# A transformer layer on one core: the first stages in another order, and the last rows normalised by two engines

**Profile.** How to read it: one execution, slowest core, us unless ns; L and a number is a source line. 1 busy time by engine, 2 the same in 40 slices (tenths; PEclk the granted TensorE clock), 3 DMA queues, 4 the chain that set the end, 5 groups by cost and what they waited for, 6 DMA issues and landing times.

```text
span 1646.7 us, 36680 instructions
## 1 busy us (share of the span) xinstructions
PE 1598.4 (97%) x13686; PEld 693.7 (42%) x13686; DVE 1362.5 (83%) x1414; ACT 1250.3 (76%) x2325; POOL 418.1 (25%) x470
## 2 busy tenths in 40 slices
PE   5989999999999999999999999999999999999998
PEld 3534433444434443344434444344434444344327
DVE  7778888987899789997899879997899879997805
ACT  5546777877787778877787877877787877887893
POOL 8545133035002330025002330025002330024101
PEclk9989999999999999999999999999999999999999
DMA  6711121201001010100102010100101010100000
GB/s 172 138 49 44 61 59 52 47 2 18 17 2 33 2 27 9 34 2 5 30 2 34 2 27 8 34 2 2 33 2 34 2 21 15 34 2 1 2 15 26
DMA packets 34126, 45.34 MB, mean 28 GB/s; under 512 B 5108, under 2 KB 20868, under 8 KB 33940
## 3 DMA queue, kind: packets, MB, share of 16 engines
q1 hardware_dynamic: 33952, 43.00, 11.6%
HBM read 27.68 MB, written 14.68 MB: 26 GB/s over the span
## 4 chain that ended last, share of the span: by engine, by line
PE 91%; DVE 3%; ACT 3%; issue 2%; POOL 1%; DMA 0%; SPq 0%; ACTq 0%; DVEq 0%; POOLq 0%
PE bank L486 33%; PE bank L466 27%; PE wide L447 11%; PE bank L575 6%; PE bank L583 3%; PE bank L425 2%; ACT ring L1053 2%; PE bank L551 2%; DVE maxes L764 2%; PE bank L496 1%; PE bank L413 1%; PE bank L537 1%; POOL ring L1204 1%; PE wide L583 1%; PE bank L457 0%
## 5 line engine op out<-in xcount | busy, mean ns | idle before, releaser
L764 DVE TENSOR_REDUCE maxes<-wide 128x2 f32<-128x1024 f32 x1024 | 1236.0, 1225 | 145.8 <-PE wide L447 145.0
L1053 ACT ACTIVATE ring<-bank 128x512 f32<-128x512 f32 x2010 | 1089.7, 596 | 247.6 <-PE bank L466 147.2
L466 PE MATMUL bank<-queries,keys 50*128 50x512 f32 x2010 | 737.9, 446 | 11.2 <-ACT ring L1053 8.4
L447 PE MATMUL wide<-keys,queries 48*128 48x512 f32 x2048 | 733.5, 447 | 5.5 <-DVE maxes L764 5.5
L486 PE MATMUL bank<-ring,values 128*17 128x256 f32 x7936 | 635.3, 392 | 4.3 <-ACT ring L1053 4.3
L466 PEld LDWEIGHTS bank<-queries,keys 50*128 50x128 f32 x2010 | 304.5, 185 | 448.5 <-ACT ring L1053 324.5
L447 PEld LDWEIGHTS wide<-keys,queries 48*128 48x128 f32 x2048 | 298.2, 185 | 21.0 <-issue 20.9
L486 PEld LDWEIGHTS bank<-ring,values 128*17 128x17 f32 x7936 | 131.5, 95 | 343.9 <-issue 203.6
L1245 POOL TENSOR_SCALAR mparts<-maxs 128x16 fp32r<-128x16 f32 x32 | 6.9, 217 | 466.2 <-DVE maxs L772 466.2
L1323 POOL TENSOR_TENSOR relu<-relu 128x512 f32<-128x512 f32 x56 | 58.4, 1042 | 188.9 <-ACT relu L1108 188.9
L1327 POOL TENSOR_TENSOR hidden<-relu,hidden 128x512 fp32r<-128x512 f32 x56 | 71.9, 1284 | 4.7
(11 more groups left out here) (140 smaller groups left out, 881.0 us busy)
## 6 DMA issues: line engine op xcount, KB each, us to landing
queries<-q_parts SPq DMA_DIRECT2D x96, 128.0 KB, 4.2
q_parts<-xT_lo SPq DMA_DIRECT2D x30, 256.0 KB, 2.0
x<-x SPq DMA_DIRECT2D x7, 512.0 KB, 5.8
out<-x SPq DMA_DIRECT2D x14, 256.0 KB, 2.2
keys<-k_parts SPq DMA_DIRECT2D x24, 128.0 KB, 4.8
ring<-x SPq DMA_DIRECT2D x2, 1024.0 KB, 6.5
x_slice<-x SPq DMA_DIRECT2D x2, 1024.0 KB, 11.2
queries<-mrows SPq DMA_DIRECT2D x128, 4.0 KB
```

What stands on the lines that cost most here:

```text
L447: ins = e.matmul(bank[:, half * BANK:(half + 1) * BANK], queries[rows, b % SLOTS, gp, q * P:(q + 1) * P], keys[rows, b % NG * GP + gp, at ...
L466: e.matmul(bank, keys[rows, b % NG * GP + g // 2, kt * P:(kt + 1) * P], queries[rows, b % SLOTS, g // 2, :]).then_inc(s_score, 1)
L764: e.tensor_reduce(maxes[:, b % 2, q, 2 * gp:2 * gp + 2, at], wide[n % 2][:, :].rearrange("p (j n) -> p j n", j=2), AX_X, ALU.max) \
L1053: e.activation(probs[n % RING], banks[USE["s", n][0]], ACT.Exp).then_inc(s_exp, 1)
```

**Old kernel.**

| what | value |
|---|---|
| median of 3 runs | 1650.99 us (1647.19 to 1652.17) |
| the profiled execution | 1648.53 us, its span 1646.7 us |
| TensorE matmuls (PE) | 1598.4 us busy, 97% of the span |
| VectorE (DVE) | 1362.5 us, 83% |
| ScalarE (ACT) | 1250.3 us, 76% |
| GpSimd (POOL) | 418.1 us, 25% |

**Computes.**

```python
def attn(x):                                    # x: layernormed, (1, 4096, 256)
    q = x @ q_w.T + q_b
    xd = conv(x, conv_w, stride=2, width 3, one filter per channel) + conv_b
    k, v = xd @ k_w.T + k_b, xd @ v_w.T + v_b   # 2048 rows
    att = softmax(einsum('bhnd,bhmd->bhnm', q, k) / sqrt(16))
    return einsum('bhnm,bhmd->bhnd', att, v) @ out_w.T + out_b
def ffn(x):
    h = bitlinear(x, w_fc) + gate * (x @ v.T @ fast_b.T @ u.T)
    r = maximum(h, 0.0)
    return bitlinear(r * r, w_proj)
x = x + attn(layernorm(x))
x = x + ffn(layernorm(x))
```

**Modification.**

- Loads: the first slice comes in two loads of 512 tokens, with the identity between them; then the query weights, slice 1, the convolution's and the key weights, slice 2, the value weights, slice 3. The one semaphore of the constants becomes four.
- Slice 0: statistics and the reciprocal roots by halves; VectorE normalises tiles 0, 2, 4, 6 and ScalarE 1, 3, 5, 7. Before, GpSimd had the even ones. In slice 1 ScalarE takes six of eight tiles and GpSimd two.
- Order: the value products of slice 0 follow its keys; the first of slice 1 comes before the keys of slice 3. ScalarE, VectorE and GpSimd have their calls in a matching order.
- Projection: its two parts, with their layer norm, stand in two steps of the loop instead of one. For the chunks 0 to 6 GpSimd, not VectorE, adds the epsilon to the variance.
- End: of each half of the last rows VectorE normalises one tile and ScalarE the other; the last products with the upper part of the hidden values are issued before those with the lower part, whose semaphore is waited for between them.

```diff
-        prologue = [*turns[0], ("q", 0), *turns[1], *key_uses[0], *sel_uses[0], *turns[2], *key_uses[1],
-                    *sel_uses[1], *turns[3], *key_uses[2], *sel_uses[2], *key_uses[3], *sel_uses[3],
-                    *value_uses[0], *value_uses[1], *value_uses[2], ("place", 0), *value_uses[3], ("low",)]
+        prologue = [*turns[0], ("q", 0), *turns[1], *key_uses[0], *sel_uses[0], *value_uses[0], *turns[2], *key_uses[1],
+                    *sel_uses[1], *turns[3], *key_uses[2], *sel_uses[2], value_uses[1][0], *key_uses[3], *sel_uses[3],
+                    value_uses[1][1], *value_uses[2], ("place", 0), *value_uses[3], ("low",)]
+
+        ACT_TILES = ((1, 3, 5, 7), (0, 1, 3, 4, 5, 7), (1, 3, 5, 7), (1, 3, 5, 7))
+        DVE_TILES = ((0, 2, 4, 6), (), (), ())
+        POOL_TILES = ((), (2, 6), (0, 2, 4, 6), (0, 2, 4, 6))
         for key in prologue:
...
-        TAIL_GROUPS = ((0, 1), (2, 3), (), (5, 6), (7, 8), (9, 10), (11, 12), (13, 14), (15,), (16,))
+        TAIL_GROUPS = ((0, 1), (2,), (3,), (5, 6), (7, 8), (9, 10), (11, 12), (13, 14), (15,), (16,))
...
         def norm_group(c, h):
-            return NSC + 2 * c + h
...
+            return NSC + 1 + 2 * c + h
+
+        def guarded_by_gpsimd(group):
+            return norm_group(0, 0) <= group < norm_group(LAST, 0)
...
             def turn_half(s, h):
-                e.wait_ge(s_const, 9 * 16)
-                e.wait_ge(s_xn_act, (s * ST + (h + 1) * QT) // 2)
-                e.wait_ge(s_xn_pool, (s * ST + (h + 1) * QT) // 2)
+                e.wait_ge(s_ident, 16)
+                e.wait_ge(s_xn_act, normalised(ACT_TILES, s, h))
+                if s == 0:
+                    e.wait_ge(s_xn_dve, normalised(DVE_TILES, s, h))
+                else:
+                    e.wait_ge(s_xn_pool, normalised(POOL_TILES, s, h))
...
             def values_of(s, pair):
                 i, bank = lend(("v", s, pair))
+                if s == 0 and pair == 0:
+                    e.wait_ge(s_vw, 2 * 16)
...
             def turn_x2(c, h):
                 key = ("tx", c, h)
                 at_bank = lend(key)
-                e.wait_ge(s_rows2, QT * c + HT * (h + 1))
+                if c == LAST:
+                    e.wait_ge(s_rows2, QT * c + h + 1)
+                    e.wait_ge(s_rows2_late, h + 1)
+                else:
+                    e.wait_ge(s_rows2, QT * c + HT * (h + 1))
...
@@ -615,13 +640,16 @@
             keys_of(0, 0)
             keys_of(0, 1)
             place_keys(0)
+            for pair in range(2):
+                values_of(0, pair)
             for h in range(2):
                 turn_half(2, h)
-                early = max_scores(early, early + 4)
+            early = max_scores(early, early + 4)
             for c in range(KC):
                 keys_of(1, c)
                 early = max_scores(early, early + 4)
             place_keys(1)
+            early = max_scores(early, early + 4)
             for h in range(2):
                 turn_half(3, h)
                 early = max_scores(early, early + 4)
@@ -629,15 +657,16 @@
                 keys_of(2, c)
                 early = max_scores(early, early + 4)
             place_keys(2)
+            values_of(1, 0)
             for c in range(KC):
                 keys_of(3, c)
+                early = max_scores(early, early + 8 - 4 * c)
+            place_keys(3)
+            early = max_scores(early, early + 4)
+            for s, pair in ((1, 1), (2, 0), (2, 1)):
+                values_of(s, pair)
                 early = max_scores(early, early + 4)
-            place_keys(3)
-            for s in range(3):
-                for pair in range(2):
-                    values_of(s, pair)
-                    early = max_scores(early, early + 4)
-            early = max_scores(early, early + 4)
+            early = max_scores(early, 2 * BLOCK_UNITS)
             place_max(0)
...
-                if f >= LATE_LAG:
+                if LATE_LAG <= f < FT + LATE_LAG - 1:
                     e.wait_ge(s_lower_late, f - LATE_LAG + 1)
                     for q in range(QT):
-                        i = USE["n", LAST, q][0]
-                        ins = narrow(LAST, q, [f - LATE_LAG], banks[i][:, 0:C])
-                        if f == FT + LATE_LAG - 1:
-                            ins.then_inc(s_filled[i], 1)
+                        narrow(LAST, q, [f - LATE_LAG], banks[USE["n", LAST, q][0]][:, 0:C])
+            e.wait_ge(s_upper_late, FT)
+            for q in range(QT):
+                e.matmul(banks[USE["n", LAST, q][0]][:, 0:C], hidden[:, 0, FT - 1, q * P:(q + 1) * P], w2[:, FT - 1, :],
+                         start=False, stop=False)
+            e.wait_ge(s_lower_late, FT)
+            for q in range(QT):
+                i = USE["n", LAST, q][0]
+                e.matmul(banks[i][:, 0:C], hidden[:, 1, FT - 1, q * P:(q + 1) * P], w2[:, FT - 1, :],
+                         start=False, stop=True).then_inc(s_filled[i], 1)
...
-                e.wait_ge(s_aggr, group + 1)
-                at = slice(t0, t0 + len(tiles))
-                e.tensor_scalar(meanvar[:, at, 1], meanvar[:, at, 1], LN_EPS, None, ALU.add).then_inc(s_var, 1)
+                if not guarded_by_gpsimd(group):
+                    e.wait_ge(s_aggr, group + 1)
+                    at = slice(t0, t0 + len(tiles))
+                    e.tensor_scalar(meanvar[:, at, 1], meanvar[:, at, 1], LN_EPS, None, ALU.add).then_inc(s_var, 1)
 
             def stats_of_slice(s):
                 e.wait_ge(s_x[s], 16)
-                layer_norm_stats(s, [xs[s][:, t, :] for t in range(ST)], s * ST)
+                layer_norm_stats(s + 1, [xs[s][:, t, :] for t in range(ST)], s * ST)
+
+            def stats_of_half(h):
+                e.wait_ge((s_x[0], s_x_second)[h], 16)
+                layer_norm_stats(h, [xs[0][:, t, :] for t in range(h * QT, (h + 1) * QT)], h * QT)
+
+            def normalise_half(h):
+                at = slice(h * QT, (h + 1) * QT)
+                e.wait_ge(s_rstd, h + 1)
+                e.scalar_tensor_tensor(out=shift[:, at], in0=meanvar[:, at, 0], scalar=-1.0, in1=rstd[:, at],
+                                       op0=ALU.mult, op1=ALU.mult).then_inc(s_shift, 1)
+                for t in DVE_TILES[0][2 * h:2 * h + 2]:
+                    tokens = xs[0][:, t, :]
+                    e.tensor_scalar(tokens, tokens, meanvar[:, t, 0:1], rstd[:, t:t + 1], ALU.subtract, ALU.mult) \
+                        .then_inc(s_xn_dve, 1)
...
             def normalise_late(h):
+
                 e.wait_ge(s_rstd, norm_group(LAST, h) + 1)
-                for q in range(HT * h, HT * (h + 1)):
-                    e.tensor_scalar(x2_late[:, q, :], x1_late[:, q, :], meanvar[:, q, 0:1], rstd[:, q:q + 1],
-                                    ALU.subtract, ALU.mult).then_inc(s_rows2, 1)
+                q = HT * h
+                at = slice(q + 1, q + HT)
+                e.scalar_tensor_tensor(out=shift[:, at], in0=meanvar[:, at, 0], scalar=-1.0, in1=rstd[:, at],
+                                       op0=ALU.mult, op1=ALU.mult).then_inc(s_shift, 1)
+                e.tensor_scalar(x2_late[:, q, :], x1_late[:, q, :], meanvar[:, q, 0:1], rstd[:, q:q + 1],
+                                ALU.subtract, ALU.mult).then_inc(s_rows2, 1)
...
-            stats_of_slice(0)
-            e.wait_ge(s_const, 9 * 16)
+            for h in range(2):
+                stats_of_half(h)
+            for h in range(2):
+                normalise_half(h)
+            e.wait_ge(s_qw, 2 * 16)
             e.tensor_scalar(qbs[:, :], qb[:, :], SCALE, None, ALU.mult).then_inc(s_qbs, 1)
             e.tensor_scalar(qw[:, :, :], qw[:, :, :], SCALE, None, ALU.mult).then_inc(s_qbs, 1)
+            e.wait_ge(s_ident, 16)
             e.tensor_reduce(minus_rows[:, :], ident[:, :].rearrange("p (r i) -> p r i", r=2)[:, :, SPLIT:ROWS], AX_X,
                             ALU.add).then_inc(s_minus_col, 1)
...
-            e.wait_ge(s_rstd, 1)
-            e.scalar_tensor_tensor(out=shift[:, 0:ST], in0=meanvar[:, 0:ST, 0], scalar=-1.0, in1=rstd[:, 0:ST],
-                                   op0=ALU.mult, op1=ALU.mult).then_inc(s_shift, 1)
             stats_of_slice(1)
-            stats_of_slice(2)
             lower_queries(0)
             convolve(0)
-            stats_of_slice(3)
+            stats_of_slice(2)
             lower_keys(0)
             convolve(1)
-            reduce_max(0, 6)
+            stats_of_slice(3)
+            reduce_max(0, 2)
             lower_keys(1)
-            reduce_max(6, 14)
+            reduce_max(2, 12)
             lower_keys(2)
-            reduce_max(14, 18)
+            reduce_max(12, 18)
             lower_keys(3)
             reduce_max(18, BLOCK_UNITS)
...
             def normalise_slice(s):
-                e.wait_ge(s_shift, s + 1)
-                for t in range(1, ST, 2):
+                if s:
+                    e.wait_ge(s_shift, s + 2)
+                for t in ACT_TILES[s]:
```

(136 more changed lines are left out.)

5 lines of the change are left out of this document (2 added, 3 removed).

**Predicted.** TensorE, busy for 97% of the span, was taken to bound the long middle, so only its idle time at both ends counted. 7 + 0.8 + 0.5, about 8.5 us off 1651 us, gave 1642.5 us, between 1637 and 1649.

**After the run.** The kernel needs nearly the same time, 0.22% more.

The change made the kernel slightly slower. The median of 12 runs is 1652.77 us (1651.13 to 1659.96) against 1650.68 us before (12 runs), and the ratio is 1.0022 with a 95% interval of 1.0013 to 1.0031. I had forecast 1642.5 us with a range of 1637 to 1649, so the time lies outside the range and on the other side of no change. The profiled execution took 1651.45 us, its span is 1649.6 us.

A forecast was written before the change was run, and what follows sets the result against it.

The forecast's parts named there:

- 7 us less at the start: First stages: earlier first tiles, 5 to 5.5 us, and 2 us from value products moved into TensorE's gap; about 7 us.
- 1.3 us less at the end: Tail: 0.8 us from normalising on two engines and 0.5 us from splitting the last eight products.
- The earlier first tiles: Start: first transposes at about 9.5 us, second slice's last ones at about 20 us; some 5 to 5.5 us gained.
- The gap filled by value products: TensorE at 20 to 30 us: two value products, some 4 us, move into idle time; only 2 us counted.
- My sentence on the other side: First stages: new ScalarE and GpSimd queue order delays keys of slices 1 to 3 and the maxima; 1656 us, slower 0.04.
- the rival: First stages: late keys keep TensorE at the lower clock longer, costing the start's gain and some 5 us; slower 0.04.
- Normalising the last tiles on two engines: Tail, second half: one normalisation on each engine instead of two on VectorE beside GpSimd; some 0.8 us gained.
- The last eight products: Tail: half of these TensorE products no longer wait for the lower part; 0.5 us gained.
- the projection in two steps: Loop: both steps lie under TensorE and give nothing, or a few tenths.

The follow-up runs named there:

- mixed kernels: Changed kernel with 34 units and value products back: 1.0031; with VectorE's statistics back too: 1.0028; with ScalarE's order back as well: 1.0044.

**Why the prediction was wrong.**

I forecast 1642.5 us, with 7 us less at the start and 1.3 us less at the end (8.3 us together, where I took off 8.5). Measured were 1652.77 us against 1650.68, 2.1 us more.

**The main cause.** The kernel became slower because the new order of the calls in the first stages costs more than the new loads and halves gain. With the new loads, halves and tiles (the front) and the old order, called the good kernel from here on, it is faster than before (ratio 0.9971, 0.9959 to 0.9982); with the new order it is slower (1.0022); and the order alone, put into the kernel before, gives 1.0060 (1.0043 to 1.0076). The loop's first exponential starts at 90.86 us in the good kernel, at 94.62 us in the kernel before, and at 98.42 us in the changed kernel, and most of that distance is still there at the loop's last exponential (3.3 of 3.8 us between the changed kernel and the one before). From 110 to 1600 us TensorE is busy for 1475 of 1490 us in the kernel before, so little there can take up a late start.

**The earlier first tiles: right in direction, and lost later.** I forecast first turned tiles at 9.5 us instead of 14.31, and measured 9.98; the keys of slice 0 started 4.7 us earlier. That 5 to 5.5 us of this would stay was the step that failed: of the lead nothing was left at the first maximum. It follows only if the same work stands behind it. In the changed kernel the statistics of slice 2 stand behind the first queries and the first convolution in VectorE's queue (they end at 25.8 us), so GpSimd starts its tiles of slice 2 at 28.6 us and ends them at 34.2 us, ScalarE takes its own at 29.8 us, behind the copies of the placed keys, and VectorE has the statistics of slice 3 in front of the first maximum. The first maximum (the first of 32 that VectorE takes of block 0's scores before the loop) starts at 35.96 us, before 35.88. Putting VectorE's statistics back did not help (ratio 1.0007 against 1.0005 for the same kernel without that edit): TensorE had its value products there instead, and in that execution the keys of slice 0 at the lower clock. Several queues held the same place, and undoing one left the others. Even with the old order the term was too large: the good kernel was 3.9 us ahead at the keys of slice 0, 2.1 us ahead from the first maximum to the 32nd, and 3.8 us ahead at the first exponential.

**The gap filled by value products: wrong sign.** I saw TensorE busy for 6.02 of 10 us at 20 to 30 us and counted 2 us for two value products moved there. The hole was filled (9.63 of 10 us). The other stretch that I read, 60 to 70 us, was full (9.93), but the value products start there only at 67.24 us. More than that, TensorE's work was not what the loop waited for. The loop waits for VectorE's 32 maxima of 1.2 us each, and what counts is that each finds its scores ready. The value products used to stand between those scores, each followed by the scores for two maxima; the two together take TensorE 2.6 to 2.8 us, and VectorE 2.4 us for its two maxima. With two value products moved forward in the good kernel, and the scores that had stood between them set two pairs at a time behind the last keys, the loop started 5.2 us later (96.03 us for 90.86) and the ratio rose from 0.9971 to 1.0009: TensorE's waits for maxima rose from 3.2 to 6.8 us, and stretches at the lower clock followed. How much of this is the products' new place and how much that of the scores was not separated. The idle share of an engine in an early stretch was read as a place for a gain, though filling it emptied a stretch that was balanced.

**The reordered queues: the danger that I named.** My sentence on the other side (1656 us) was that ScalarE's and GpSimd's new order makes the keys late and gives the start's gain away. This is what happened, and I gave it too small a chance (0.04 for slower): no term of the sum followed ScalarE's queue. Put alone into the good kernel, ScalarE's new order moved the start of the loop by 5.7 us and the ratio from 0.9971 to 1.0022: TensorE waits 4.0 us for tiles of slices 2 and 3 that ScalarE normalises only after the keys have been placed. A further 2.9 us are one line of TensorE's order that the sum left out; it lets TensorE make the scores of exactly 32 maxima, not 34, before the 32 are combined and turned. VectorE then idles 5.0 us, and has six more maxima to take before the loop where it had four. With this line alone put back the loop starts at 95.53 us and the ratio is 1.0005.

**The sum of the 7.6 us** between the changed kernel and the one with the old order: the first maximum is 2.2 us later (35.96 less 33.75), the way from there to the 32nd is 0.8 us longer, and the way from the 32nd to the first exponential is 4.6 us longer (12.08 for 7.51), of which 2.9 are the scores for two maxima (above) and 1.7 the value products of slice 3 at the lower clock (3.57 us for 1.89). How the first 3 us divide between ScalarE's order and the value products stays open. In the good kernel each costs over 5 us alone. That they don't add in the changed kernel fits with the value products covering part of ScalarE's delay: taken out again there, they left TensorE waiting 3.05 us for ScalarE's tiles of slice 2. GpSimd's order was not tried alone, and in the kernel before the order costs 10.2 us at the first exponential, where these parts were not taken apart.

**The clock.** The granted clock of TensorE drops from 2.4 to 1.2 GHz for stretches in the first 110 us in all of these kernels, mostly behind waits of TensorE. In the changed kernel the mean clock of 80 to 110 us is 0.71, 0.84 and 0.60 by tens, in the kernel before 0.84, 0.84 and 0.81. The Trainium skill, "TensorE: Matmul & The Clock Gate", Part 1, says that "the default state is throttled, and activity releases the throttle". The traces agree only in part: the low stretches follow waits, but from 0 to 10 us the rows of the kernel before give 1.00 while TensorE is busy for 0.00 of 10 us, and the same waits are not always followed by the low clock. Behind waits of 0.96, 0.63 and 0.36 us the value products of slice 3 took 1.89 us in the good kernel, and behind 0.97, 0.62 and 0.38 us they took 3.43 us in the kernel before. I had named the clock in the rival but put no price on it in the sum. In the good kernel's trace it cost 2.4 us at the keys of slice 0 (6.14 us, where another kernel with the same calls up to there took 3.70) and spared 1.5 us behind the transpose of the maxima. Either can be the luck of that one execution: no run shows that they belong to the order. The comparison of the ratios, over 10 or 12 executions, doesn't rest on one execution's clock.

**The end: one term right, one with the wrong sign.** Normalising the last tiles on two engines was to give 0.8 us, and from the last exponential to the first products of the hidden layer the changed kernel is 0.73 us shorter. One tile takes 0.41 us on VectorE before GpSimd's additions begin (1623.07 us) and 0.85 us beside them. The Trainium skill, "GPSIMD Engine Reference", section 1, says that GpSimd's SBUF interfaces are shared with VectorE, with contention for VectorE's instructions in a 2-port mode or with two SBUF inputs; the doubling agrees with the sharing, and which mode this instruction ran in no row shows. The last eight products were to give 0.5 us by not waiting for the lower parts. But in the kernel before they did not wait: the sixteen last products ran without a gap (2.13 us), and the first tile's two were done after ten of them, so that VectorE could scale it 1.47 us after the first (1639.92 to 1641.39). With all four upper parts in front the first tile is complete only after thirteen, and VectorE starts 1.82 us after the first (1642.51 to 1644.33), 0.35 us later. The two together are the 0.4 us that the end gave. I had taken the wait at the semaphore for granted without a row that shows it.

**The loop.** That the projection in two steps would give nothing, or a few tenths, was right: the distance to the kernel before is 3.56 us at the 17th exponential and 3.32 us at the last. In between something does move: from the 285th to the 296th exponential the distance is only 1.5 to 1.9 us, and at the 297th it is 3.47 us again. What a dozen exponentials gain is given back by the next.

**What to carry to other kernels.**

- When several engines work through queues of their own, an earlier start is worth only what the last wait before the bound stage lets through. The bound stage is the long one that one engine fills, here the loop. Follow each engine's queue up to the event that starts that stage (here the maxima of the first block), not up to the first piece of work that comes earlier.
- Before moving work into a hole of the busiest engine, see what that work separates where it stands. If it stands between requests to another engine, it may be what keeps the two in step.
- Judge a change made of a front and an order by running both alone. Orders of several engines belong together: three of the mixed kernels here (1.0028, 1.0031, 1.0044) came out no faster than the kernel with the whole new order (1.0022), and far from the one with the old (0.9971).
- Read marks of single traces together with the ratio of many executions. Where a trace says 5.7 us and the ratio some 8 us, the direction is shown and the size is not.

**What the runs showed of the hardware.**

- Small waits of TensorE can cost more than their length, but don't each time. In the kernel with only the value products moved, waits of 1.18 and 0.63 us for VectorE were followed by four key products of 3.45 us; in the changed kernel waits of 1.18 and 0.64 us were followed by four key products of 1.98 us.
- Where a stretch of lower clock falls can differ between executions with the same calls before it. The eight products for the keys of slice 0 took 6.14 us in one kernel and 3.70 us in another whose queues are the same up to there. Of the changed kernel's 12 executions the slowest had a mean clock of 0.987 and took 1659.96 us, the fastest 0.993 and 1651.13 us.
- Other marks repeat closely. The changed kernel and the one with the scores for two more maxima are the same up to the 32nd maximum, and their two executions give 35.96 and 36.03 us for its first, 86.34 and 86.40 us for its 32nd.
